# Two attention layers and two feed-forward layers on one core: a table for TensorE's work in attention, and the second feed-forward bias on another engine

### Which function is being tuned?

```python
x = x + tanh(g_xattn[0]) * L0_xattn(layernorm(x), ctx, mask)
x = x + tanh(g_ffn[0])   * L0_ffn(layernorm(x))             # x @ W[idx] + b[idx]
x = x + tanh(g_xattn[1]) * L1_xattn(layernorm(x), ctx)
x = x + tanh(g_ffn[1])   * L1_ffn(layernorm(x))

def xattn(x, ctx):                        # 16 heads, 154 keys
    q, k, v = heads(x @ Wq.T + bq), heads(ctx @ Wk.T + bk), heads(ctx @ Wv.T + bv)
    a = q @ k.T * scale                   # layer 0: clipped, and the mask added
    return merge(softmax(a) @ v) @ Wo.T + bo

def quant_linear(x, w, b):                # L1_ffn: h = relu(quant_linear(x, w1, b1)); quant_linear(h, w2, b2)
    xq, s_in = quant_act_uint8(x)         # one scale, from the maximum of all of x
    wq, s_w = quant_weight_int8_perchannel(w)
    return xq @ wq.T + round(b / (s_in * s_w)) * s_in * s_w
```

### Which lines change?

- A table for each layer says which events TensorE does in each of the 16 units. PV 0, PV 1, PV 3 and WO 0 stand further from what they need, and XT 0 and XT 1 share a unit.
- In unit k TensorE does the scores of unit k, no longer those of k+1; the transposes still follow in unit k+3.
- The copies of turned probabilities are shared: in layer 0 13 of 16 units' by ScalarE and 3 by VectorE, in layer 1 8 and 8; a copy that would overwrite what a PV event still reads waits for that event.
- VectorE takes the events of some units ahead of its part of the softmax (`EVENTS_EARLY`), and statistics, normalisation and GpSimd's additions of `bo` to `X` have tables of their own.
- In the last stage the output bias is no longer added to `X` by GpSimd; TensorE adds it as a 65th product (bfloat16, three rows that sum to the bias) into each of the four banks of a step. VectorE, not GpSimd, adds the scaled result to `X`; GpSimd has nothing left in the loop.

```diff
-WINDOW = {1: [("Q", 2)], 2: [("Q", 3)], 3: [("PV", 3)], 4: [("WO", 0)], 5: [("WO", 1)], 6: [("WO", 2)],
-          7: [("WO", 3), ("PV", 0)], 8: [("XT", 0)], 9: [("XT", 1)], 10: [("XT", 2)], 11: [("XT", 3), ("PV", 1)],
-          13: [("Q", 0)], 14: [("Q", 1)], 15: [("PV", 2)]}
-DRAIN = {16: [("Q", 2)], 17: [("Q", 3)], 19: [("PV", 3)], 20: [("WO", 0)], 21: [("WO", 1)], 22: [("WO", 2)],
-         23: [("WO", 3)]}
-OF_BEFORE = (("Q", 2), ("Q", 3), ("PV", 3), ("WO", 0), ("WO", 1), ("WO", 2), ("WO", 3))
-OF_NEXT = (("XT", 0), ("XT", 1), ("XT", 2), ("XT", 3), ("Q", 0), ("Q", 1))
+WINDOWS = (
+    {0: [("Q", 2)], 2: [("Q", 3)], 3: [("PV", 3)], 5: [("WO", 0)], 6: [("WO", 1)], 7: [("WO", 2)],
+     8: [("PV", 0), ("WO", 3)], 9: [("XT", 0), ("XT", 1)], 10: [("XT", 2)], 11: [("XT", 3)], 12: [("PV", 1)],
+     13: [("Q", 0)], 14: [("Q", 1)], 15: [("PV", 2)]},
+    {1: [("Q", 2)], 2: [("Q", 3)], 3: [("PV", 3)], 5: [("WO", 0)], 6: [("WO", 1)], 7: [("WO", 2)],
+     8: [("PV", 0), ("WO", 3)], 9: [("XT", 0), ("XT", 1)], 10: [("XT", 2)], 11: [("XT", 3)], 12: [("PV", 1)],
+     13: [("Q", 0)], 14: [("Q", 1)], 15: [("PV", 2)]})
+NEXT_QUERIES = (2, 2)
+STATS_AT = ((0, 1, 3, 5), (1, 1, 1, 2))
+NORMALISED_AT = ((6, 7, 8, 8), (4, 5, 5, 7))
+PRE_ADD_AT = ((8, 9, 10, 14), (8, 8, 11, 15))
+EVENTS_EARLY = ((5, 6, 7, 8), (5, 7, 8))
+PT_ON_ACT = ((0, 2, 3, 4, 5, 6, 7, 8, 11, 12, 13, 14, 15), (2, 3, 4, 6, 7, 8, 11, 14))
+REST_ON_ACT = ((0,), (0, 3))
...
+        def copied_by(l, mine, kind, k):
+            t = k - LAG_T
+            if t >= UNITS or (kind == "first" and t < 0):
+                return False, False, None
+            u = t % UNITS
+            main = (u in PT_ON_ACT[l]) == mine
+            rest = u % SUB == SUB - 1 and (u // SUB in REST_ON_ACT[l]) == mine
+            first = not any((v in PT_ON_ACT[l]) == mine for v in range(u - u % SUB, u))
+            g = u // SUB - 1
+            after = None
+            if (main or rest) and first:
+                if t < 0 or kind == "end":
+                    after = former_use(l, kind, "PV", g)
+                elif g >= 0:
+                    after = use_of(l, kind, "PV", g)
+                elif kind != "first":
+                    after = use_of(l, kind, "PV", 3)
+            return main, rest, after
...
+            def copy_pT(l, unit0, a, kind, k):
+                main, rest, after = copied_by(l, True, kind, k)
+                t = k - LAG_T
+                if after is not None:
+                    act.wait_ge(a_full, a + after + 1)
+                if main or rest:
+                    act.wait_ge(t_full, unit0 + (t + 1 + CREDIT))
+                if main:
+                    act.activation(pT[:, 0:HPG, (t % SUB) * P:(t % SUB + 1) * P],
+                                   PTM.rearrange("p (h q) -> p h q", h=HPG), ACT.Copy).then_inc(ptm_out, 1)
+                if rest:
                     act.activation(pT[:, HPG, :], PTR, ACT.Copy).then_inc(ptr_out, 1)
...
+                    early = k in EVENTS_EARLY[l]
                     if early:
-                        for name, i, use, hi in events_of(k - 1):
-                            event(l, name, i, a_static + use, a + use, h + (hi + 1), step)
-                    if l:
+                        events(k)
+                    if l == 0:
+                        if (carried or k >= 1) and k - 1 < UNITS:
+                            maxima(l, unit0, k - 1)
+                        if not draining:
+                            clamps(unit0, k, carried)
+                        if not early:
+                            events(k)
+                        if (carried or k >= 2) and k - 2 < UNITS:
+                            reciprocals(l, unit0, k - 2)
+                    else:
                         if not draining:
                             maxima(l, unit0, k)
+                        if not early:
+                            events(k)
                         if (carried or k >= 1) and k - 1 < UNITS:
                             reciprocals(l, unit0, k - 1)
-                    else:
-                        if not draining:
-                            clamps(unit0, k, carried)
-                        if (carried or k >= 1) and k - 1 < UNITS:
-                            maxima(l, unit0, k - 1)
-                        if (carried or k >= 2) and k - 2 < UNITS:
-                            reciprocals(l, unit0, k - 2)
-                    for name, i, use, hi in () if early else events_of(k - 1):
-                        of = step + 1 if draining else step
-                        event(l, name, i, a_static + use, a + use, h + (hi + 1), of)
-                        if (l, name) == (1, "WO"):
-                            n = of * SUB + (i - SUB)
-                            dve.wait_ge(a_free, a + (use + 1))
-                            dve.tensor_reduce(final["max"][:, bass.ds(n, 1)], tile_of(n), axis=AX.X, op=ALU.max)
-                            dve.bn_stats(f_stats[:, i, :], tile_of(n)).then_inc(f_stats_done, 1)
-                            if i == SUB - 1:
-                                dve.wait_ge(f_stats_done, of * (SUB + 1) - 1)
-                                dve.memset(wait_pad[:, :], 0.0)
-                                for s in range(SUB):
-                                    last = dve.bn_aggr(f_meanvar[:, s, :], f_stats[:, s, :])
-                                last.then_inc(f_stats_done, 1)
-                                dve.wait_ge(f_stats_done, of * (SUB + 1))
-                                dve.tensor_copy(final["meanvar"][:, bass.ds(of * SUB - SUB, SUB), :],
-                                                f_meanvar[:, :, :]).then_inc(f_aggr_done, 1)
-                    if l == 1 and (carried or k >= LAG_T) and k - LAG_T < UNITS:
-                        copy_pT(unit0, k - LAG_T)
-                    if (l, kind, k) == (0, "end", max(DRAIN) - 1):
+                    copy_pT(l, unit0, a, kind, k)
...
-                if kind == "first":
-                    pe.wait_ge(a_free, a)
-                    pe.wait_ge(s_free, unit0 * 2 + CREDIT)
-                    scores(0, now)
                 for k in ks:
-                    if not draining and (k + 1 < UNITS or kind in ("first", "full")):
-                        pe.wait_ge(s_free, unit0 * 2 + ((2 * k if carried else max(2 * k, 0)) + CREDIT))
-                        if k + 1 == UNITS:
-                            pe.wait_ge(a_free, a + (Q0_USE if carried else Q0_USE_FIRST) + 1)
-                        scores((k + 1) % UNITS, now if k + 1 < UNITS else after)
+                    if not draining:
+                        if k % SUB == 0:
+                            g = k // SUB
+                            if not carried:
+                                of_group = g - CH
+                            elif of_next(l, "Q", g):
+                                of_group = former_use(l, kind, "Q", g)
+                            else:
+                                of_group = use_of(l, kind, "Q", g)
+                            pe.wait_ge(a_free, a + (of_group + 1))
+                        pe.wait_ge(s_free, unit0 * 2 + ((2 * k - 2 if carried else max(2 * k - 2, 0)) + CREDIT))
+                        scores(k, now)
                     for name, i, use, _ in events_of(k):
 
-                        pe.wait_ge(a_free, a + (use if (name, i) in (("WO", 0), ("Q", 0)) else use - 1))
+                        need = use - 1
+                        if (name, i) == ("WO", 0):
+                            need = max(need, use_of(l, kind, "PV", 3) + 1)
+                        elif (name, i) == ("Q", 0):
+                            need = max(need, use_of(l, kind, "XT", 3) + 1)
+                        pe.wait_ge(a_free, a + need)
                         bank = a_static + use
...
+            b2_hi, b2_mid = b2_parts[:, 0, :], b2_parts[:, 1, :]
+            step(pool.tensor_copy(b2_hi, v))
+            step(pool.tensor_tensor(v, v, b2_hi, ALU.subtract))
+            step(pool.tensor_copy(b2_mid, v))
+            step(pool.tensor_tensor(v, v, b2_mid, ALU.subtract))
+            pool.tensor_copy(b2_rows[0:1, :], b2_hi[0:1, :]).then_inc(bias_row, 1)
+            pool.tensor_copy(b2_rows[32:33, :], b2_mid[32:33, :]).then_inc(bias_row, 1)
+            pool.tensor_copy(b2_rows[64:65, :], v[64:65, :]).then_inc(bias_row, 1)
...
-            step(pool.tensor_tensor(b2_r[:, :], v, row_tmp[:, 2, :], ALU.mult))
-            pool.sem_inc(bias_row, 1)
-            def outputs(step, k):
-                for s in range(SUB):
-                    n = step * SUB + s
-                    pool.tensor_tensor(tile_of(n), tile_of(n), b2_r[:, :], ALU.add).then_inc(pre_added, 1)
-                for s in range(SUB):
-                    pool.wait_ge(pre_added, k * SUB + (s + 1))
-                    pool.wait_ge(o_scaled, k * SUB + (s + 1))
-                    n = step * SUB + s
```

(129 more changed lines are left out.)

66 lines of the change are left out of this document (32 added, 34 removed).

### What does the profiler show before the change?

How to read it: one execution, slowest core, us unless ns; L and a number is a source line. 1 busy time by engine, 2 the same in 40 slices (tenths; PEclk the granted TensorE clock), 3 DMA queues, 4 the chain that set the end, 5 groups by cost and what they waited for, 6 DMA issues and landing times. The chain is left out here.

```text
span 1725.8 us, 24026 instructions
## 1 busy us (share of the span) xinstructions
PE 1395.5 (81%) x7276; PEld 891.5 (52%) x7276; DVE 1076.8 (62%) x1987; ACT 884.3 (51%) x2763; POOL 786.7 (46%) x886
## 2 busy tenths in 40 slices
PE   4689888889889689787888788888887478896996
PEld 2446556556556367564555555555554244442432
DVE  4566656656656367556576575665756367777785
ACT  4376766766766511225444444444444056665763
POOL 1387877877877444205343434434343000004565
PEclk9779999999999699997899899898998779996999
DMA  7100000000000200010000000000000324665871
GB/s 268 50 1 1 0 0 1 1 1 1 1 0 1 65 30 0 5 51 1 1 1 0 1 0 1 1 1 0 0 1 1 104 89 193 258 265 197 311 271 73
DMA packets 31064, 96.86 MB, mean 56 GB/s; under 512 B 3204, under 2 KB 4356, under 8 KB 26884
## 3 DMA queue, kind: packets, MB, share of 16 engines
q1 hardware_dynamic: 30256, 95.66, 14.8%
q10 hardware_dynamic: 724, 0.17, 0.0%
HBM read 58.07 MB, written 37.75 MB: 56 GB/s over the span
## 5 line engine op out<-in xcount | busy, mean ns | idle before, releaser
L497 ACT ACTIVATE soft<-ps,nmax 128x154 f32<-128x154 f32 x512 | 191.9, 388 | 243.1 <-DVE nmax L680 240.6
L387 POOL TENSOR_TENSOR soft<-soft,rec 128x512 f32<-128x512 f32 x256 | 266.7, 1042 | 0.0
L385 POOL TENSOR_TENSOR pn_rem<-soft,rec 128x104 f32<-128x104 f32 x256 | 100.7, 393 | 330.8 <-DVE rec L688 330.8
L497 ACT ACTIVATE soft<-soft,nmax 128x154 f32<-128x154 f32 x512 | 210.5, 414 | 67.8 <-DVE nmax L680 67.0
L392 POOL TENSOR_TENSOR soft<-soft,mask_add 128x616 f32<-128x616 f32 x128 | 178.0, 1391 | 110.6 <-DVE soft L669 110.1
L693 DVE COPY pT<-ps 128x512 f32<-128x512 f32 x128 | 88.1, 689 | 202.2 <-PE ps L985 201.4
L669 DVE TENSOR_SCALAR soft<-ps 128x616 f32<-128x616 f32 x128 | 101.8, 795 | 159.9 <-PE ps L985 159.2
L379 POOL TENSOR_TENSOR X<-X,bo_row 128x512 f32 (+1 forms) x96 | 122.1, 1286 | 103.7 <-DVE bo_row L615 90.1
L985 PE MATMUL ps<-ident,soft 128*128 128x128 f32 x1024 | 165.0, 287 | 0.0
L876 PE MATMUL ps<-k_hi,q_hi 64*128 64x308 f32 x512 | 111.1, 431 | 53.8 <-ACT soft L497 43.5
L985 PEld LDWEIGHTS ps<-ident,soft 128*128 128x128 f32 x1024 | 130.3, 150 | 9.0
(11 more groups left out here) (193 smaller groups left out, 3170.4 us busy)
## 6 DMA issues: line engine op xcount, KB each, us to landing
h_spill<-hx SPq DMA_DIRECT2D x56, 512.0 KB, 2.6
xq_t<-h_spill SPq DMA_DIRECT2D x16, 1024.0 KB, 5.7
raw<-h_spill SPq DMA_DIRECT2D x12, 1024.0 KB, 5.1
raw<-w SPq DMA_DIRECT2D x8, 1024.0 KB, 5.9
out<-X SPq DMA_DIRECT2D x8, 1024.0 KB, 4.6
X<-x_in SPq DMA_DIRECT2D x1, 5120.0 KB, 29.1
pT<-WkT SPq DMA_DIRECT2D x2, 1024.0 KB, 7.9
soft<-WvT SPq DMA_DIRECT2D x2, 1024.0 KB, 11.2
```

The lines of the kernel that those rows point to most:

```text
L385: pool.tensor_tensor(pn_rem[:, slot, :].rearrange("p (h k) -> p h k", h=HPG)[:, :, 0:REM], pr[:, slot, :, P:KEYS], r.broadcast_to([P, HPG, ...
L387: pool.tensor_tensor(pr[:, slot, :, 0:P], pr[:, slot, :, 0:P], r.broadcast_to([P, HPG, P]), ALU.mult).then_inc(pn_done, 1)
L497: i = act.activation(pr[:, k % PR_BUFS, h, :], src, ACT.Exp, bias=nmax[:, k % 2, h:h + 1], accum_out=rsum[:, k % PR_BUFS, h:h + 1])
```

### How fast was the old version?

| | us |
| --- | --- |
| time, median of 3 runs | 1724.4 |
| the profiled execution: its time | 1727.85 |
| the profiled execution: its span | 1725.8 |
| busy in the span: TensorE | 1395.5 (81%) |
| VectorE | 1076.8 (62%) |
| ScalarE | 884.3 (51%) |
| GpSimd | 786.7 (46%) |

### What was predicted before the run?

TensorE was taken to bound attention (84 to 86% busy) and a ring of engines the last stage, at 17.37 us a step. Savings in last stage, layer 0 and layer 1: 1724.4 - 17 - 24 - 38 = 1645 us, range 1605 to 1700.

### What happened to the run time?

The kernel now needs 7.7% less time.

The changed kernel took 1591.1 us (median of 4 runs, 1586.71 to 1593.67) against 1724.9 us for the kernel before beside it: a ratio of 0.9229, with a 95% interval of 0.9206 to 0.9251. That is 133.8 us less, where 79 us less was forecast. The profiled execution has a span of 1587.2 us. TensorE is busy for 1339.5 us of it (84%), VectorE for 1062.8 (67%), ScalarE for 896.6 (56%) and GpSimd for 711.3 (45%).

What follows compares the result with a forecast made beforehand.

Steps and rivals of the forecast that it cites:

- a wait that was said to stay: Layer 1 attention: TensorE's scores waiting for ScalarE's exponentials; said to stay, since scores still need the banks of two units before.
- Layer 1: Attention of layer 1: table and shared copy about 3 us a step, denser work perhaps 2 more; together about 38 us.
- The clock: Layer 1 attention: TensorE's clock, 0.87 to 0.90 against 0.97 in layer 0; denser work may give 2 us a step more.
- Layer 1's other waits: Layer 1 attention: waits for exponentials, residual and copy, 45.2 us in 5.6 steps; table and shared copy take about 3 a step.
- Layer 0: Attention of layer 0: moved events take most waits for lower parts, residual wait partly stays; net 3 us a step, 24 us.
- 0.8 us a step had been put down for them: Layer 0 attention: new wait of a probability copy for PV, costing about 0.8 us a step.
- The last stage: Last stage: step falls from 17.37 to 15.1 us; 2.2 us x 7 and 2 us at the tail give 17 us.
- where 2 had been put down: Tail of the last stage: 2 us saved, counted within its 17 us.
- as the rows had shown: Last stage: VectorE's rounding takes 0.92 us beside GpSimd's additions and 0.43 us without them.
- The strongest way to end slower: Attention: TensorE waits for softmax chains, 5 us a step in sixteen steps, giving 1787 us; chance of slower 0.09.

### Why was the prediction right in direction and wrong in size?

The kernel got 133.8 us faster, and the forecast had been 1645 us, 79 us faster, with a lower end of 1605 us. The miss is layer 1, and in it a wait that was said to stay.

- **Layer 1: 38 us forecast, 94.6 us measured.** The step that failed was that the scores' wait for ScalarE's exponentials "stays, as scores still need the banks of two units before". They do, but the exponentials were late for a reason that could be removed. VectorE stood for up to 5.3 us, and 201.4 us in all, at the copy of turned probabilities, which TensorE turned only after its event, while finished scores lay in PSUM; so the maxima, the exponentials and two units later TensorE were late. This is the main cause of the outcome: with VectorE's copy put after the maxima in the kernel before, and nothing else changed, layer 1 took 522.4 us instead of 604.4, 82.0 us less. The change took away the wait for exponentials, 43.5 us before and 3.6 now, by doing the scores in their own unit, which alone took 54.7 us off layer 1. Sharing the copies worked on other waits: with the copies put back on VectorE layer 1 took 40.1 us more, while the wait for exponentials stayed at 3.9 us. The Trainium skill (TensorE: Matmul & The Clock Gate, "Architectural detail") says of ScalarE and VectorE that their queues are strictly first in, first out; the runs agree, since the same instructions in another order are worth 82.0 us.
- **The clock: 2 us a step forecast, about 5.6 measured.** The forecast had the right mechanism, that the granted clock would rise with fewer waits, and sized it too small. Over layer 1 it rose from 0.88 to 0.96, and TensorE's busy time for the same products fell from 492.5 to 447.6 us, 44.9 us in eight steps. That waits bring the clock down was shown by filling three of them a step with useless transposes in the kernel before: the clock of layer 1 rose from 0.88 to 0.94, TensorE's own products there took 35.7 us less, and the kernel took 24.9 us less.
- **Layer 1's other waits: the table and the shared copies were given 3 us a step between them, 24 us in eight steps.** All of TensorE's waits but the one for exponentials fell by 9.8 us together, so this term was put too high. (With the 2 us of the clock it makes 40 us in eight steps, where the forecast had 38.) The two are not independent either. With the copies on VectorE and the scores in their own unit the tables bring nothing (549.7 and 549.9 us); with the copies shared they bring 31.4 us.
- **Layer 0: 24 us forecast, 25.6 us measured.** The tables account for all of it: with the old ones this stage took 563.1 us instead of 533.9, 29.2 more. The shared copies cost 3.6 us in eight steps (0.8 us a step had been put down for them). The forecast gave the shorter way from scores to transposes no price here. It is 7.2 to 7.4 us in eight steps, about 0.9 us a step; part of it shows in TensorE's wait for GpSimd's normalisation, 18.0 us, and 14.7 with the scores one unit ahead again. That the sum came out close was luck in part, as the tables brought more than was given to them.
- **The last stage: 17 us forecast, 13.8 us measured.** A step takes 14.67 us, where 15.1 was forecast; the stage is bound by TensorE's 64 products and four bias products, which were put at 14.7. The term that was mis-sized is what the steps had cost: the forecast took 17.37 us for each of seven, but TensorE had done two of them in 13.81 us each before it waited for the other engines, so the seven had taken 113.8 us and not 121.6. They take 102.9 us now, 10.9 less. What follows TensorE's last product took 9.5 us before and 6.8 now, 2.8 less, where 2 had been put down. The first step is no faster, 27.2 and 27.0 us: in both kernels GpSimd prepares the bias beside the first roundings, and six of these took 8.24 us before and take 6.77 now, 1.13 each. The rounding in the loop went from a mean of 780 ns to 425 with GpSimd out of it, as the rows had shown. The Trainium skill (GPSIMD Engine Reference, "Specifications") states that GpSimd shares its SBUF interfaces with VectorE and contends with it in certain forms of instruction; this case agrees, at 0.92 us for a rounding beside GpSimd's additions and 0.43 without.
- **The strongest way to end slower** was the lost unit between scores and transposes, put at 5 us a step in sixteen steps. The price exists at 0.9 us a step in layer 0, and in layer 1 it is buried under a gain.

What stays open is how much of layer 1's last 12.6 us (522.4 against 509.8) each part of the change gives; how much of the gain of the scores in their own unit comes from VectorE's order, and how much from needing the banks later; and the 4.5 us ahead of the first scores, of which six other executions show 1.8 to 3.7.

### What carries over to other kernels?

When a wait ends at an engine that was itself idle just before, follow it one engine further back: here TensorE waited for ScalarE, ScalarE for VectorE's maxima, and VectorE stood idle at an unrelated copy, with the input of those maxima ready. In a queue that is worked in order, put first what is ready and what other engines wait for, and behind it what itself waits for a late partner; that one exchange alone took 82.0 us off a stage from which the whole change took 94.6. And price a short wait of TensorE by its clock as well, since in this kernel about half of what went from that stage, 44.9 us, stood in TensorE's busy time.

### What did the runs show of the hardware that was not expected?

Adding work to TensorE made the kernel faster: 184 useless transposes in layer 1 (eight in each of three units a step, but for unit 0 of the first step, which has nothing to turn), 25.6 us of busy time, took 24.9 us off the kernel. Two granted levels make up the mean, 1.2 and 2.4 GHz. In the kernel before the clock stood at the lower one from about 911 to 914 us, right after a wait of 1.56 us, and again from about 1030.5 to 1034 us after another of 1.56 us. The four microseconds around the first, in the kernel before (a mean of 0.63):

```profile
910.00:914.00 4.00, 2.89 (x10) 2.25 (x11) 2.13 (x5) 2.65 (x14) 2.31 (x3) 0.63 0.00 0
```

Not every such wait brought the clock down: one of 1.50 us ahead of 895.48 us was followed by products at full speed (12 products of 512 columns in about 2.9 us, as elsewhere at the upper level).
